# Edge records staged through eight buffers of two chunks instead of four of four

### What does this kernel compute?

```
h = relu(layernorm(x))
h = h @ W_lin + b_lin
x = x + relu(segment_sum(h[dst] + edge_attr @ W_edge + b_edge, src))
h = relu(layernorm(x))
# gcn(h, W, b), with the nodes' own loops added to the edges and w = 1 there:
#   deg = segment_sum(w, src); dinv = rsqrt(deg) or 0
#   segment_sum(dinv[src] * w * dinv[dst] * (h @ W)[dst], src) + b
x = x + gcn(relu(gcn(h, W1, b1)), W2, b2)
```

### What was edited?

`STG`, the chunks in a stage buffer, goes from 4 to 2, and `NSTG`, the number of buffers, from 4 to 8. A unit stays at 16 chunks, and the room for the stage the same. Refills (`refill`, `stage_edges`, `stage_meta`), the waits of GpSimd for a buffer, the counts of scatters and the tests for loads of records (`held`, `end`) all follow from the two constants, so each now stands for two chunks. The zeroing of 16 tiles, which was spread over 12 refills, is spread evenly over 24.

```
-    STG = 4
-    NSTG = 4
+    STG = 2
+    NSTG = 8
     UNIT = STG * NSTG
...
                     sp.wait_ge(scattered[k], (n + 1) * 16 * STG)
                     stage_edges(n + 1, k)
                     stage_meta(n + 1, k)
-                    for _ in range(2 if k == 0 or n == 0 and k == 1 else 1):
-                        if zeroed < ZLATE:
-                            zero_tile(sp, zeroed, zeros_mid if zeroed < ZMID else zeros_late)
-                            zeroed += 1
+                    while (zeroed - ZFIRST) * FIRST * NSTG < (ZLATE - ZFIRST) * (n * NSTG + k + 1):
+                        zero_tile(sp, zeroed, zeros_mid if zeroed < ZMID else zeros_late)
+                        zeroed += 1
```

### What does the profiler show before the change?

The page is one execution under the profiler, slowest core; times in us unless marked ns, Lnnn a source line. Parts: engine busy times, 40 slices in busy tenths (PEclk is TensorE's granted clock), DMA queues, the critical chain, the costliest instruction groups (busy, mean ns, idle before and its releaser), DMA issues.

```text
span 899.8 us, 19743 instructions
## 1 busy us (share of the span) xinstructions
PE 814.1 (90%) x5447; PEld 609.8 (68%) x5447; DVE 530.0 (59%) x2141; ACT 473.8 (53%) x1903; POOL 428.1 (48%) x433
## 2 busy tenths in 40 slices
PE   5676699999989989978888878999999999999997
PEld 4226488889978989877777868887555556555554
DVE  7979789899979989877677768866000004000002
ACT  1101799899979989977777767872100102000001
POOL 2677777777777777777777777400000000000000
PEclk9755699999989999997989898999999999999999
DMA  7797878776656566656466556457888886888862
GB/s 256 237 311 246 255 193 244 219 201 193 197 152 177 171 182 204 179 171 187 130 173 182 179 141 190 149 190 292 291 302 315 303 298 229 310 298 302 311 246 73
DMA packets 160353, 199.73 MB, mean 222 GB/s; under 512 B 118287, under 2 KB 127422, under 8 KB 153843
## 3 DMA queue, kind: packets, MB, share of 16 engines
q1 hardware_dynamic: 128600, 135.60, 48.1%
q10 hardware_dynamic: 18298, 48.52, 14.8%
q0 software_dynamic: 13344, 14.54, 5.4%
HBM read 118.83 MB, written 78.75 MB: 220 GB/s over the span
## 4 chain that ended last, share of the span: by engine, by line
PE 35%; POOL 33%; issue 16%; DMA 10%; SPq 2%; DVE 2%; POOLq 0%; ACT 0%; DVEq 0%; ACTq 0%
POOL records L534 33%; PE acc L996 29%; DMA records<-stage 6%; DMA stage<-metaX 4%; PE acc L882 1%; PE acc L900 1%; SPq L370 1%; PE acc L939 1%; DVE z_sb L1415 1%; SPq L417 1%; PE acc L884 1%; PE acc L944 1%; PE acc L816 0%; PE acc L817 0%; SPq L374 0%
## 5 line engine op out<-in xcount | busy, mean ns | idle before, releaser
L534 POOL DMA_INDIRECT records<-stage x416 | 422.4, 1015 | 145.9 <-issue 122.0
L939 PE MATMUL acc<-ohw,ohd 128*128 128x128 f32 (+1 forms) x1300 | 274.2, 293 | 0.0
L708 ACT ACTIVATE arena<-acc 128x256 f32<-128x256 f32 (+1 forms) x625 | 239.4, 383 | 50.5 <-PE acc L944 31.5
L996 PE MATMUL acc<-arena,ohd 128*128 128x447 f32 (+1 forms) x700 | 263.0, 537 | 0.0
L1261 DVE TENSOR_SCALAR ohd<-iotaD,rec 128x128 f32<-128x128 f32 x650 | 203.3, 313 | 78.4 <-PE acc L944 37.9
L944 PE MATMUL acc<-rec,ohs 128*128 128x66 f32 x1300 | 227.0, 257 | 0.0
L996 PEld LDWEIGHTS acc<-arena,ohd 128*128 128x128 f32 x700 | 132.4, 189 | 129.3 <-issue 129.2
L939 PEld LDWEIGHTS acc<-ohw,ohd 128*128 128x128 f32 x1300 | 205.7, 198 | 0.0
L944 PEld LDWEIGHTS acc<-rec,ohs 128*128 128x128 f32 x1300 | 204.6, 198 | 0.3
L660 ACT ACTIVATE ohw<-ohs,rec 128x128 f32<-128x128 f32 x450 | 182.6, 406 | 27.6 <-DVE ohs L1262 27.4
L1262 DVE TENSOR_SCALAR ohs<-iotaF,rec 128x128 f32<-128x128 f32 x650 | 195.2, 300 | 0.1
(11 more groups left out here) (181 smaller groups left out, 450.4 us busy)
## 6 DMA issues: line engine op xcount, KB each, us to landing
arena<-wmat SPq DMA_DIRECT2D x50, 1562.5 KB, 7.7
wmat<-arena ACTq DMA_DIRECT2D x72, 390.5 KB
rec<-records SPq DMA_DIRECT2D x25, 680.0 KB
records<-rec SPq DMA_DIRECT2D x16, 884.0 KB, 4.9
stage<-in_edge_attr_dram SPq DMA_DIRECT2D x103, 128.0 KB
wmat<-arena ACTq DMA_DIRECT2D x24, 391.0 KB
records<-stage POOLq DMA_INDIRECT x416
rec<-records SPq DMA_DIRECT2D x25, 204.0 KB
```

The costliest lines, as they stand in the source:

```text
L534: pool.indirect_dma_start(out=records[:, :], out_offset=bass.IndirectOffsetOnAxis(ap=stage[0:n, k, c, REC:ROW].bitcast(I32), axis=0), in_= ...
L708: act.activation(rows[:, par, :, at:at + n], work[j % 2][:, 0:2 * P].rearrange("p (m n) -> p m n", m=2)[:, :, 0:n], ACT.Copy)
L939: pe.matmul(b[:, P:P + n], ohd[:, s, :], ohw[:, s, P - n:P], start=True, stop=(j < TC - 1), skip_group_check=True)
L996: mm = pe.matmul(acc[:, to:to + n], hslot[:, k, :], wslot[:, k, at:at + n], start=first, stop=False, skip_group_check=True)
```

### What were the times without the change?

| | before |
|---|---|
| time, median of 3 runs | 902.82 us (902.64 to 906.44) |
| profiled execution, its span | 902.25 us, 899.8 us |
| TensorE busy | 814.1 us (90%) |
| VectorE, ScalarE busy | 530.0 us (59%), 473.8 us (53%) |
| GpSimd busy | 428.1 us (48%) |
| chain that ended last | GpSimd's scatters 33%, TensorE's products with `wmat` (L996) 29%, issue 16%, DMA 10% |

### Faster or slower?

Change in run time: +0.39%.

The kernel with eight buffers of two chunks takes 906.72 us (median of 20 runs, 904.06 to 911.39), the kernel before 903.19 us (20 runs, 900.00 to 907.97). The ratio is 1.0039, with a 95% interval of 1.0024 to 1.0053: about 3.5 us slower. The profiled execution has a span of 904.2 us against 899.8.

The account below looks back on a forecast made before the run. GpSimd's scatters were taken to pace the kernel until about 577 us, with 323 us after them untouched. Gain of 0.8 us and cost of 0.5 us were summed to nothing: 903.0 us, range 899.5 to 907.0.

Parts of the forecast that it names:

- the upper end: Top of the predicted range, 907.0 us: TensorE enters the last tile at clock 0.52, costing about 4 us.
- the sum: Whole-kernel total of the predicted effects: -0.8 us from buffer waits plus 0.5 us for added waits, taken as nothing.
- GpSimd sets the pace until its last scatter: Until about 577 us, GpSimd's 416 scatters, one per chunk, were said to pace the kernel.
- the rest is fixed: What follows the scatters, 323 us, was said to be untouched by the change.
- The ring: Stage buffers between SyncE's loads and GpSimd's scatters; eight holding the same 16 chunks could return at most 0.8 us.
- SyncE still keeps up with twice the refills: On SyncE's DMA queue, issuing a refill takes 1.1 us, against 2.6 us for GpSimd's two chunks.
- The strongest way to a slower end: Before the last tile, TensorE idles some 3.6 us instead of 1.0, then runs at clock 0.52: about 4 us, 907 us.
- The wait of GpSimd at the additional buffer boundaries: GpSimd's second wait, between scatters, should disappear in the 0.305 us gap; 0 to 0.5 us was added for it.

### Why was the prediction right in its range and wrong on SyncE?

The prediction was 903.0 us, range 899.5 to 907.0, with 0.80 on a change of less than 0.5%. Measured were 906.7 us, 0.39% slower: the case that it held likeliest, but at the upper end of the range, and clear of noise where nothing was forecast. That it is inside owes something to luck: the upper end was drawn for another cause, a lower clock of TensorE in the last tile, and the cause that did act stood in the sum at nothing.

- **GpSimd sets the pace until its last scatter, and the rest is fixed: right for this change.** The last scatter moved from 574.7 to 578.7 us, and what follows it took 325.1 us before and 325.5 after.
- **The ring can return at most the 0.8 us that GpSimd waited for buffers: not put to the test,** as the wait grew to 6.2 us. How far it could grow was not asked.
- **SyncE still keeps up with twice the refills: this is the step that failed.** It set 1.1 us for a refill against 2.6 us in which GpSimd scatters two chunks, an average over the whole stage. Measured from one refill to the next, with the wait, the branch and the test, it is 1.6 us, still less than 2.6. But SyncE isn't free to refill all the time. After the change it loads the records of the first three tiles until 108 us, and from 123.5 to 131.1 us it jumps back to the head of its loop over tiles and reads the next tile's numbers. Between 95 and 205 us it had waited 37.7 us for scatters before, and only 0.4 after: it had no room left.
- **The main cause of the loss is this lateness of SyncE.** A transfer costs its queue as much for two chunks as for four (0.38 and 0.63 us against 0.39 and 0.64). So after the first record loads it couldn't catch up before it stopped again, and GpSimd waited 5.3 us at 137 us. With the doubled refills put alone into the kernel before, it took 907.1 us, 0.43% over before. With the whole change kept, but the first round of SyncE's loop written out, so that its jump back and part of its arithmetic fell away there, it took 901.9 us, 0.19% under before, and GpSimd waited for no buffer beyond its usual gap of 0.305 us. How much of this is the jump's and how much the arithmetic's was not tried apart.
- **The finer tests for record loads cost something on their own; where is not shown.** Alone, with refills of four chunks, they cost 0.32% (0.15 to 0.49), though by this account they should have cost nothing; with the first round of the loop written out they no longer did (0.26% under before). That speaks for the same place, but the traces of both show waits of GpSimd that are much alike (1.8 and 2.2 us beyond the gaps). Taken back out of the whole change they left it at 0.29% over before, which is not clear of the 0.39%. The two parts don't add up (0.43 and 0.32 against 0.39 for both); that they draw on the same spare time of SyncE would explain it, but is argued and not shown.
- **The strongest way to a slower end, a pause of TensorE before the last tile and a lower clock in it: not what happened here.** After the change that pause was 0.91 us, at full clock. But it did happen in two other kernels. With the round written out in the kernel before, GpSimd ended 2.0 us earlier, TensorE paused 2.17 us and ran until 585 us at half clock, and the gain was lost: the profiled span is 1.2 us longer than before. With the finer tests taken out of the whole change TensorE paused 2.35 us, and 2.4 of the 3.9 us that its profiled span was longer than before came after the last scatter.
- **The wait of GpSimd at the additional buffer boundaries disappears in its usual gap between two scatters: right,** 0.305 us before and after, but for the two places where SyncE was late.

The even spread of the zeroing of `records` was not tried alone. But the doubled refills alone, without that spread, gave the loss, and the whole change with the round written out, which has it, doesn't show the loss.

### What carries over to other kernels?

When a transfer is cut in two, count the time of the queue that issues it, with waits and branches, from one issue to the next, and compare it in the stretch where that queue has the most else to do, not over the whole stage. The queue's own waits tell how much room is left there; room on average doesn't help a ring of buffers that runs dry once. The Trainium skill, in "DMA: Bandwidth & Descriptors", section "Rules for kernel authors", asks to coalesce many small transfers into one large one, since under 64 KB one pays mostly overhead; this case's traces agree for the issue of the metadata, with 0.63 us for two chunks (5 KB) and 0.64 us for four (10 KB). The attributes, 64 and 128 KB, are not under that size, and their issue didn't get cheaper either (0.38 and 0.39 us).

### What did the runs show of the hardware that was not expected?

- The time to issue a transfer didn't fall with its size: the median was 382 ns for attributes of two chunks against 387 for four, and 632 against 637 ns for metadata.
- After the jump back to the head of its loop over tiles, SyncE did nothing that the profile shows for 3.85 us (at 123.9 us) and 5.18 us (at 204.4 us). Before the change the same jump took 3.9 us (from 114.2 us) and GpSimd did not wait after it: all buffers had been refilled by then. Writing out one round took this pause out of the critical stretch and shortened the rest of the round: the refill that GpSimd waited for came 7.8 us sooner, 4.1 us of it at the jump. That was worth more than the whole change cost: 906.7 us became 901.9.
- An earlier end of GpSimd's scatters, ahead of TensorE, didn't always shorten the kernel. With the round written out in the kernel before, they ended 2.0 us earlier; TensorE paused for 2.17 us in place of 1.02 before the last tile, its granted clock was then 0.50 until 585 us, and what follows the last scatter took 3.2 us longer. With a pause of 2.35 us, in the whole change with tests per four chunks, the clock was 0.76 from 582 to 589 us, and what follows took 2.4 us longer. Both are single executions, and that the earlier end lengthened the pause is not shown: in the second GpSimd ended later than before.
